# The gate's SiLU built from exponentials and a logarithm, tile by tile, inside the running attention

## The diff under test

For batches 0 to 6, the one SiLU activation and the table loads around it are replaced by silu(x) = x * exp(min(x, 0) - ln(1 + exp(-|x|))), made tile by tile in a new 128x512 buffer. Each of the four tiles takes four slots, so that they run from slot 1 of j = 0 to slot 0 of j = 2. In the first of its slots VectorE makes |x| (and multiplies the tile before by its sigmoid), in the second ScalarE takes Exp, in the third ScalarE takes Ln with a bias of one and VectorE makes min(x, 0) minus that, in the fourth ScalarE takes Exp. The high part of the probabilities in slots 5 and 7 of j = 0, which VectorE cast, goes to ScalarE as in the other odd slots. The last batch keeps the SiLU activation after the attention's last group.

```diff
@@ -1106,9 +1111,10 @@
 
         return not isinstance(b, int) or G * b + j + ahead < G * B
 
-    def opens(s, j):
-
-        return j == 0 and s in (5, 7)
+    def opening(j, s):
+
+
+        return divmod(2 * GH * j + s - 1, 4)
 
     def before(b, j):
         return (b, j - 1) if j > 0 else (b - 1, G - 1)
@@ -1179,6 +1185,8 @@
         pool.wait_ge(ones_set, 2 * n + 1)
         pool.memset(v_cols[n][:, :, :, 2, :].bitcast(F32), 1.0).then_inc(ones_set, 1)
         pool.wait_ge(ones_set, 2 * n + 2)
+        if n == 1:
+            pool.memset(one[:], 1.0).then_inc(ones_set, 1)
 
     def ahead_scalar(act, n):
         if n < 2:
@@ -1325,11 +1333,16 @@
         weights_read(act)
         v_high_part(act, 1, 10, 1, 0)
 
-        def open_gate(b):
-
-            act.wait_ge(acc_added, 16 * (b + 1))
-            act.activation(gate[:], gate[:], ACT.Silu).then_inc(gate_done, 1)
-            nc.scalar.preload_act_table_set("natural_log_exp_and_others")
+        def sigmoid_part(nth, at):
+            if at == 1:
+                act.wait_ge(magnitude, nth + 1)
+                act.activation(opened[:], opened[:], ACT.Exp, scale=-1.0).then_inc(sigmoid_step, 1)
+            elif at == 2:
+                act.wait_ge(sigmoid_step, 3 * nth + 1)
+                act.activation(opened[:], opened[:], ACT.Ln, bias=one[:]).then_inc(sigmoid_step, 1)
+            else:
+                act.wait_ge(log_sigmoid, nth + 1)
+                act.activation(opened[:], opened[:], ACT.Exp).then_inc(sigmoid_step, 1)
 
         def step(b, j):
             g = G * b + j
@@ -1357,15 +1370,16 @@
                 if s == 6 and has(b, j, "max0"):
                     max_high(0, BANK["max0"], made(b, j, "max0"), g + 1)
                 exponentials(unit, pair)
-                if s == 5 and j == 0 and has(b, 1, "x0"):
-                    open_gate(b - 1)
+                n, at = opening(j, s)
+                if has(b, 1, "x0") and 0 <= n < TT and at > 0:
+                    sigmoid_part(TT * (b - 1) + n, at)
                 if pair == 0 and (h >= 2 or not first):
                     head_out(unit - 2, g if h >= 2 else g - 1, (j if h >= 2 else j + 1) % 2, (h - 2) % GH)
                 if s == 0 and j == 0 and not first:
                     values(*before(b, j), 3)
                 if s == 2 and not first:
                     invert(g - 1, (j + 1) % 2)
-                if pair == 1 and not opens(s, j):
+                if pair == 1:
                     high_probs(unit, 1)
                 if s == 1:
                     max_high(1, BANK["max1"], made(b, j, "max1"), g)
@@ -1381,7 +1395,8 @@
         head_out(UNITS - 1, G * B - 1, 1, 3)
         invert(G * B - 1, 1)
         ctx_high(G * B - 1, G - 1)
-        open_gate(B - 1)
+        act.wait_ge(acc_added, 16 * B)
+        act.activation(gate[:], gate[:], ACT.Silu).then_inc(gate_done, 1)
 
     def vector(dve):
         def high_probs(unit, pair):
@@ -1412,11 +1427,28 @@
             part = slice(half * W2, (half + 1) * W2)
             dve.wait_ge(aux_done, ready)
             dve.tensor_tensor(aux[bank][:, 0:W2], aux[bank][:, 0:W2], o_bias[:, part], ALU.add).then_inc(att_done, 1)
-            if tt == 0 and half == 0:
-                dve.wait_ge(gate_done, b + 1)
+            if half == 0:
+                dve.wait_ge(tile_opened, TT * b + tt + 1)
             dve.wait_ge(att_done, nth + 1)
             dve.tensor_tensor(gate[:, tt, part], aux[bank][:, 0:W2], gate[:, tt, part], ALU.mult
                               ).then_inc(aux_read[bank], 1)
+
+        def gate_magnitude(b, n):
+            if n == 0:
+                dve.wait_ge(acc_added, 16 * (b + 1))
+            dve.wait_ge(tile_opened, TT * b + n)
+            dve.scalar_tensor_tensor(opened[:], gate[:, n, :], -1.0, gate[:, n, :], ALU.mult, ALU.max
+                                     ).then_inc(magnitude, 1)
+
+        def open_tile(b, n):
+            dve.wait_ge(sigmoid_step, 3 * (TT * b + n + 1))
+            dve.tensor_tensor(gate[:, n, :], gate[:, n, :], opened[:], ALU.mult).then_inc(tile_opened, 1)
+
+        def sigmoid_log(b, n):
+            nth = TT * b + n
+            dve.wait_ge(sigmoid_step, 3 * nth + 2)
+            dve.scalar_tensor_tensor(opened[:], gate[:, n, :], 0.0, opened[:], ALU.min, ALU.subtract
+                                     ).then_inc(log_sigmoid, 1)
 
         def max_low(pair, bank, g):
             dve.wait_ge(max_high_done, 2 * g + pair + 1)
@@ -1473,12 +1505,19 @@
                     ctx_low_part(g - 2, 0)
                 if s == (5 if j == 2 else 4) and j != 1 and not first:
                     ctx_low_part(g - 1, (j - 1) % G)
-                if pair == 0 or opens(s, j):
+                n, at = opening(j, s)
+                if has(b, 1, "x0") and 0 < n <= TT and at == 0:
+                    open_tile(b - 1, n - 1)
+                if pair == 0:
                     high_probs(unit, pair)
                 if s == 0:
                     maxima(g, GH - 1, 1)
                 elif follows(b, j, 1):
                     maxima(g + 1, (s - 1) // 2, (s + 1) % 2)
+                if has(b, 1, "x0") and 0 <= n < TT and at == 0:
+                    gate_magnitude(b - 1, n)
+                if has(b, 1, "x0") and 0 <= n < TT and at == 2:
+                    sigmoid_log(b - 1, n)
                 if s == 0 and j == 0 and not first:
                     half_product(*before(b, j), 3)
                 if pair == 0 and (h >= 2 or not first):
@@ -1495,7 +1534,7 @@
             dve.wait_ge(last_done, tt + 1)
             dve.tensor_tensor(at, at, o_bias[:], ALU.add).then_inc(att_done, 1)
             if tt == 0:
-                dve.wait_ge(gate_done, B)
+                dve.wait_ge(gate_done, 1)
             dve.wait_ge(att_done, 2 * TT * (B - 1) + tt + 1)
             dve.tensor_tensor(gate[:, tt, :], at, gate[:, tt, :], ALU.mult).then_inc(last_gated, 1)
 
...
```

More of the change, by code:

```diff
@@ L984, in sem @@
         return keep.enter_context(nc.semaphore(name))
-    v_cols1, xin1, probs, p_hi, p_lo = low
+    v_cols1, xin1, probs, p_hi, p_lo, opened = low
     qk_hi = [sb(f"{a}_hi", [P, S], F32R) for a in "qk"]
@@ L996, in attention_stage @@
     xin = [sb("x_in0", [P, D]), xin1]
+    one = sb("one", [P, 1])
     ctx_low = sb("ctx_low", [HD, S])
@@ L1033, in attention_stage @@
     xin_loaded = [sem(f"c_xin_loaded{i}") for i in range(2)]
+    magnitude = sem("c_magnitude")
+    log_sigmoid = sem("c_log_sigmoid")
+    sigmoid_step = sem("c_sigmoid_step")
+    tile_opened = sem("c_tile_opened")
     gate_done = sem("c_gate_done")
@@ L1594, in tensor @@
         v_product(pe, 1, 0, 1, 4)
-        pe.wait_ge(ones_set, 4)
+        pe.wait_ge(ones_set, 5)
         yp_read(pe)
@@ L1704, in recurrent_moe_attention_kernel @@
             xin1 = sb(both, "x_in1", [P, D])
-            sb(both, "low_rest", [P, (38656 - 36864) // 4])
+            opened = sb(both, "opened", [P, S])
             p_hi = [sb(both, f"p_hi{i}", [P, 2, S], F32R) for i in range(TT // 2)]
@@ L1721, in recurrent_moe_attention_kernel @@
                 attention_run, ahead = attention_stage(
-                    nc, keep, mem, ident, (v_cols1, xin1, probs, p_hi, p_lo),
+                    nc, keep, mem, ident, (v_cols1, xin1, probs, p_hi, p_lo, opened),
                     w_hi, w_lo, xT_hi, xT_lo, qk_bias, v_bias, o_bias, xT, x, acc_rows, out, next_ready,
```

## The program it belongs to

```python
xn = _layernorm(x, axis=-1)
s = attention(xn)                 # softmax(q k^T / sqrt(32)) v, then out_w and out_b
g = _silu(moe(xn))                # routed experts plus shared expert; the SiLU at issue
x = x + s * g
```

## The kernel as it stood

| | before |
|---|---|
| median of three runs | 1524.98 us |
| the profiled execution | 1525.51 us, span 1523.8 us, granted TensorE clock 0.987 |
| busy share PE / DVE / ACT / POOL | 95% / 68% / 61% / 64% |
| chain that ended last | PE 78%, DVE 9%, issue 5%, ACT 3% |
| p_lo on POOL (L1505), 256 times | min 2.36, median 2.40, max 2.94 us |
| norm product on DVE (L1403), 128x512, SBUF operands | min 0.68, median 0.80, max 2.88 us |
| ctx_lo on DVE (L1407), 128x512, SBUF operands | min 0.73, median 1.76, max 2.86 us |
| p_hi cast on DVE (L1391), 128x1024 | min 0.68, median 0.74, max 2.07 us |
| result on POOL (L1510), 128x512 | min 1.26, median 1.30, max 1.76 us |
| 128x512 activation from SBUF to SBUF (L1308) | mean 0.61 us |
| SiLU (L1331) | 8 times 1.92 us, and 16 table loads of 1.28 us around them |

### Profiler output for the unedited kernel

The page is one execution under the profiler, slowest core; times in us unless marked ns, Lnnn a source line. Parts: engine busy times, 40 slices in busy tenths (PEclk is TensorE's granted clock), DMA queues, the critical chain, the costliest instruction groups (busy, mean ns, idle before and its releaser), DMA issues.

```text
span 1523.8 us, 23337 instructions
## 1 busy us (share of the span) xinstructions
PE 1442.3 (95%) x7524; PEld 1158.6 (76%) x7524; DVE 1028.6 (68%) x1674; ACT 936.2 (61%) x1281; POOL 977.1 (64%) x590
## 2 busy tenths in 40 slices
PE   3999999998999999899999999999999999999986
PEld 2777777777888888766777777777778778778764
DVE  6776666532343222588788788888788887887784
ACT  3433333323555444377867877878778778778775
POOL 1444444444665764477688688687787687787775
PEclk9999999998999999999999999999999999999998
DMA  8244444627999996436446356346337347256243
GB/s 285 106 164 166 166 165 165 263 74 243 341 328 319 272 280 157 81 58 165 80 115 154 67 140 148 67 119 149 73 111 169 59 122 161 49 147 136 59 149 83
DMA packets 106365, 234.60 MB, mean 154 GB/s; under 512 B 19632, under 2 KB 20656, under 8 KB 101952
## 3 DMA queue, kind: packets, MB, share of 16 engines
q1 hardware_dynamic: 87344, 203.29, 45.2%
q0 software_dynamic: 18960, 30.52, 10.1%
HBM read 120.98 MB, written 61.97 MB: 120 GB/s over the span
## 4 chain that ended last, share of the span: by engine, by line
PE 78%; DVE 9%; issue 5%; ACT 3%; DMA 2%; POOL 1%; SPq 0%; DVEq 0%; POOLq 0%; ACTq 0%
PE pv L1567 11%; PE gu L617 11%; PE aux L1161 9%; PE gup L906 9%; PE mx L1545 6%; PE sc L1556 6%; PE yp L921 6%; PE aux L1171 6%; PE tp L647 5%; PE aux L1580 4%; DVE neg_max L1428 3%; PE tpe L894 2%; DVE p_hi L1391 2%; ACT probs L1288 2%; PE lgT L577 1%
## 5 line engine op out<-in xcount | busy, mean ns | idle before, releaser
L1505 POOL TENSOR_TENSOR p_lo<-probs,p_hi 128x1024 fp32r<-128x1024 f32 x256 | 619.6, 2421 | 215.0 <-DVE p_hi L1391 137.1
L1288 ACT ACTIVATE probs<-sc 128x1024 f32<-128x1024 f32 x256 | 262.1, 1024 | 112.9 <-PE sc L1556 107.9
L1428 DVE TENSOR_REDUCE neg_max<-mx 128x2 f32<-128x1024 f32 x256 | 311.3, 1216 | 11.1 <-PE mx L1545 9.2
L1567 PE MATMUL pv<-p_hi,v_cols 128*96 128x512 f32 x512 | 204.0, 398 | 4.4 <-POOL p_lo L1505 4.2
L1567 PE MATMUL pv<-p_lo,v_cols 128*96 128x512 f32 x512 | 202.6, 396 | 0.0
L1391 DVE CAST p_hi<-probs 128x1024 fp32r<-128x1024 f32 x144 | 131.3, 911 | 92.0 <-ACT probs L1288 85.1
L1545 PE MATMUL mx<-k_stack,q_stack 96*128 96x512 f32 x512 | 165.7, 405 | 16.4 <-DVE neg_max L1428 15.6
L1556 PE MATMUL sc<-q_stack,k_stack 98*128 98x512 f32 x512 | 166.4, 406 | 8.1 <-ACT probs L1288 6.2
L275 POOL DMA_INDIRECT slot_table<-entry,slot_no x128 | 127.8, 999 | 43.7 <-issue 43.7
L788 POOL DMA_INDIRECT acc_rows<-ys,tokens x64 | 94.8, 1482 | 89.4 <-ACT ys L852 65.1
L906 PEld LDWEIGHTS gup<-xt,raw_gu 128*128 128x128 f32 x1024 | 144.5, 198 | 5.6 <-issue 2.2
(11 more groups left out here) (196 smaller groups left out, 3072.7 us busy)
## 6 DMA issues: line engine op xcount, KB each, us to landing
raw_gu<-in_W_gate_dram SPq DMA_DIRECT2D x32, 512.0 KB, 5.3
raw_gu<-in_W_up_dram SPq DMA_DIRECT2D x32, 512.0 KB, 8.2
raw_dn<-in_W_down_dram SPq DMA_DIRECT2D x32, 512.0 KB, 9.0
q_stack<-q_hi SPq DMA_DIRECT2D x128, 128.0 KB, 3.2
k_stack<-k_hi SPq DMA_DIRECT2D x128, 128.0 KB, 3.2
xT_hi<-xT SPq DMA_DIRECT2D x9, 1024.0 KB, 4.9
xT_lo<-xT SPq DMA_DIRECT2D x9, 1024.0 KB, 8.8
xin<-in_x_dram SPq DMA_DIRECT2D x8, 1024.0 KB, 8.3
```

The costliest lines, as they stand in the source:

```text
L1288: act.activation(probs[pair][:], sc[:], ACT.Exp, scale=SCALE).then_inc(exp_done, 1)
L1428: dve.tensor_reduce(neg_max[h // 2][:, h % 2, 2 * tp:2 * tp + 2], mx[:], AX.X, ALU.max, negate=True).then_inc(mx_read, 1)
L1505: pool.tensor_tensor(p_lo[pair][:], probs[pair][:], p_hi[pair][:].bitcast(F32), ALU.subtract).then_inc(plo_done, 1)
L1567: last = pe.matmul(pv[h % 2][0:VW, :], v_cols[c // 2][:, 2 * pair + n, (c % 2) * 2 + h // 2, first:first + 3, :] .rearrange("p b d -> p (b ...
```

## A guess before measuring

The prediction took TensorE to bound the running attention. From 1525 us it took off 8 for the SiLU and added 21 for VectorE and GpSimd excluding each other, giving 1538, lowered for slack to 1533 us, range 1517 to 1553.

## Timing with the edit

The edit cost 2.7% of the run time.

The changed kernel takes 1566.27 us (median of 4 runs, 1563.45 to 1566.81), against 1524.95 us before. The ratio is 1.0267, with a 95% interval of 1.0249 to 1.0284: 41 us slower.

The account below looks back on a forecast made before the run.

Parts of the forecast that it names:

- The gain: Running attention, batches 0 to 6: removing the SiLU and its table loads saves 7 us, perhaps 1 us more through late maxima.
- the late scores behind the SiLU: TensorE's scores after each SiLU start 4.3 us after those before, losing about 1.0 us, seven times: 7 us.
- The mutual exclusion: VectorE and GpSimd exclude each other on SBUF operands: p_lo 2.94 us instead of 2.40, ctx_lo 1.76 instead of 0.73.
- the size of the cost: VectorE's new passes beside GpSimd: 1.6 us overrun plus about 1.5 us imperfect fit per batch, some 21 us in seven.
- just full: Group j = 0: exclusive work of GpSimd and VectorE comes to about 26.1 us, just filling the group.
- allowance for bad fit: About 1.5 us per batch for imperfect fit of VectorE's and GpSimd's work, on top of 1.6 us overrun.
- The discount for slack: Slots carry slack of about 1 us for single delays, so the likeliest time was lowered from 1538 to 1533 us.
- own sum: Whole kernel: 1525 - 8 + 21 = 1538 us, before the lowering to 1533 us.
- ScalarE's passes: ScalarE's three passes of 0.61 us per tile fit between the exponentials; no cost was added for them.

## Afterwards

### Why the prediction was wrong

The change cost 41 us (1524.95 to 1566.27 us). The forecast was 1533 us, with 1517 to 1553 as its range and slower as its likeliest outcome: the direction was right and the time lies outside the range.

**The main cause.** Each tile's SiLU was given three passes of VectorE whose two tensor inputs both lie in SBUF. Such a pass did not run beside GpSimd's work on SBUF: of the 84 passes 63 started while a GpSimd instruction ran, and each of them ended only 0.54 to 0.61 us after that instruction. GpSimd makes p_lo, the low part of the probabilities, for 2.4 us of each slot of 3.3. While a pass waits, it occupies VectorE. The 84 passes took 125.5 us of VectorE (48.3, 28.5 and 48.7), where passes of one input and the same size took 56.5: 69 us of mere waiting. With it VectorE was busy in 30.42 of the 30.87 us of the group j = 1 and had become the bound there, and over the attention TensorE waited 36.6 us for the maxima that VectorE makes. With as many maxima of one input and the same size in their place the whole kernel took 1517.6 us in place of 1566.3, and that wait fell to 10.7 us; whether they wrote one element or a whole tile mattered little (1519.4 us).

**The gain was sized too low.** The prediction took 1.0 us per batch from the late scores behind the SiLU, and 8 us in all. Without SiLU and passes a batch took 107.91 us against 109.94, so 2.03 us per batch, 14.2 us in seven. The scores behind the late one were off as well: from one slot to the next they took 4.42, 3.94, 3.30 and 4.09 us, where without SiLU and passes they took 3.36, 3.32, 3.30 and 3.61. The prediction read only the first of these distances (4.3 us in the batch it looked at); the length of the whole group (28.41 against 26.71 us in j = 0) holds them all. The 14.2 us also hold the move of two p_hi (the high part of the probabilities) per batch from VectorE to ScalarE, which no run took apart. This error made the forecast too high by 6 us and so hid a part of the larger one below.

**The mutual exclusion was right.** The prediction read it from a 2.94 us p_lo beside a product on VectorE (norm), and from ctx_lo, a VectorE pass of 0.73 us alone that took 1.76 beside p_lo. The new passes confirmed it, at 0.67 to 2.79 us each. The Trainium skill, "SBUF — State Buffer", section "Who interferes with whom", states that an instruction of VectorE with two SBUF inputs contends with one of GpSimd that reads SBUF, and that `tensor_reduce` never does. The traces agree on both: 0.674 to 2.62 us for the pass that makes |x|, which reads the gate through both inputs, and 0.662 to 0.676 us for the maximum of the same tile.

**The step that failed is the size of the cost.** The prediction added up only the time in which VectorE and GpSimd can't run together, about 0.55 us for each VectorE instruction: 28.0 us in j = 1 against 26.4 to be had, "just full" in j = 0, nothing in j = 2, and 3 us per batch with an allowance for bad fit. (The group j = 1 takes 27.14 us before and 26.84 without SiLU and passes, so there was a little more room than that.) Measured against the kernel without passes, j = 0 lost 1.7 us, j = 1 4.0 and j = 2 1.7, 7.46 us per batch and 52 us in seven. That account treats two engines as if each could do other work until the other is done. VectorE takes its instructions in order, so its own time with the waits in it had to be added up as well. The six passes of j = 1 stand in the prediction with 3.5 us and occupied VectorE for 8.8. Its busy time in j = 1 was 22.0 us without passes, 25.3 with passes that never wait, and 30.4 with those of the change, in a group that takes 26.8 without them. In j = 0 and j = 2 VectorE was not full (27.0 of 28.5 us and 27.9 of 29.7), and yet each lost 1.7 us; which delayed instruction costs it there was not taken apart. From the rows of before, ctx_lo with its median of 1.76 us would have been the better price for a pass than 0.73: the 84 passes averaged 1.49.

**The discount for slack was wrong too.** The forecast went 5 us below its own sum because each slot would forgive about 1 us for a single delay. No row or run shows that figure, and the measured time lies above the sum and not below it. Moving the product with the sigmoid behind the maxima took 0.9 us off the group j = 2 and put 1.0 us on the two before it, and left the batch at 115.45 us against 115.37.

**ScalarE's passes were put at nothing.** The prediction had its three passes of 0.61 us fit between the exponentials. The lengths were about right, at 0.63, 0.72 and 0.63 us, but with these passes alone, and none on VectorE, a batch took 1.04 us more than without any, 7 us in seven. That is the smaller part: VectorE's passes alone cost 6.41 us.

The balance per batch is thus -2.03 us for the SiLU and its tables and +7.46 for the passes (1.04 with ScalarE's alone, 6.41 with VectorE's alone): +5.43, seven times 38 us. Set against the prediction's own sum of 1538 us, the passes cost 31 us more (52 in place of 21) and the gain was 6 us larger. The other 3 us of the measured 41 lie outside the steady batches; the profiled execution has 2.4 of them before the attention begins, which no experiment took up.

### What to carry to other kernels

- Before giving VectorE another pass over SBUF, ask which operation it is, how many of its tensor inputs lie there and what GpSimd reads meanwhile. Here a 0.67 us pass took up to 2.8 us with two inputs, and a maximum of one input over the same tile took 0.66 to 0.68. A single input is not enough to be safe: the cast of 128x1024, 0.67 us at its shortest, took up to 2.08.
- Price such a pass by the median of its like in the same stage (ctx_lo, 1.76 us), not by the minimum, and check that VectorE's time with the waits in it still fits the stage. Busy time of VectorE contains these waits (125.5 us for the passes, of which 69 are waiting), so the profile shows work where there is a queue.
- The cost of a short interruption is read from the length of the whole period that holds it, against one without it.

### What was not expected of the hardware

- The waiting falls mostly on VectorE. p_lo on GpSimd averages 2427 ns with the passes and 2410 ns with one-input passes (4 us in 256), and its result x + gate 1.69 us in place of 1.48 (6 us in 32), while the three passes average 1726, 1019 and 1739 ns in place of 0.67 us (69 us in 84). GpSimd was the one already running in 63 of the 84 passes. The groups of the kernel after:

```profile
L1445 DVE TENSOR_TENSOR gate<-gate,opened 128x512 f32<-128x512 f32 x28 | 48.7, 1739 | 0.0
L1440 DVE SCALAR_TENSOR_TENSOR opened<-gate 128x512 f32<-128x512 f32 x28 | 48.3, 1726 | 0.0
L1450 DVE SCALAR_TENSOR_TENSOR opened<-gate,opened 128x512 f32<-128x512 f32 x28 | 28.5, 1019 | 0.0
```

- The pass with |x| reads one and the same tile through both inputs, and it waits like the others.
- VectorE's cast p_hi has one SBUF input and waits all the same (minimum, median and maximum in ns, kernel after):

```profile
L1406 DVE CAST p_hi<-probs x128: 670/744/2084, 638.8 to 1540.1; 128x1024 fp32r<-128x1024 f32 x128
```

- The Ln pass, whose bias comes from a tile, took 0.72 us and the two Exp passes over as many elements 0.63; no run separates the function from the bias.
